# Selective-scan block: half-unit operand rows, stacked dt rows, new slot tables, and one state half multiplied on GpSimd

## The diff under test

- RM and LS hold one unit instead of two. The rows of x and B are loaded by half-units: the first half for the next unit ahead of the boundary, once the scan has used the old ones, the second half in the unit itself.
- The dt rows leave RM. They get a buffer of their own, DTR, in two copies, in which the rows of all 16 tokens of a half-unit are stacked on the partitions; SEL picks the token's. LS and RM then have 18 rows for each half of the state in place of 24.
- GpSimd computes V of the whole half 0 (512 columns), VectorE that of half 1 alone.
- TensorE makes U one token ahead, at the head of a slot, and DT behind Y instead of behind the slot's other steps; ScalarE makes the exponentials two tokens ahead.
- The tables of slots are remade, and SyncE's DMA work gets a table too. ScalarE's function tables are loaded by explicit instructions. A few operands are widened to 128 partitions; SZ and XD have three copies in place of four.

The diff, cut to its core:

```diff
-KEPT = 4
+KEPT, GATES = 4, 3
-NROW = NB * NROWB
+NROW = NB * NPROD
-POOL_COLS = 256
+AHEAD = 2
...
-POOL_LATE = {"w": 13, "xd0": 13, "xd1": 13, "r1_xb0": 14, "r1_xb1": 14, "cl0": 16, "cl1": 16, "lo_xb0": 17,
-             "lo_xb1": 17, "r1_dt0": 20, "r1_dt1": 20, "lo_dt0": 23, "lo_dt1": 25}
+POOL_LATE = {"w": 14, "xd0": 14, "xd1": 14, "r1_xb0": 14, "r1_xb1": 17, "cl0": 17, "cl1": 17, "lo_xb0": 18,
+             "lo_xb1": 18, "r1_dt": 21, "lo_dt": 25}
+SP_LATE = {"hi": 23, "mid": 26, "lo": 27, "hi_dt": 27, "mid_dt": 28, "lo_dt": 28, "rows0": 28, "decay0": 28,
+           "decay1": 29}
+SP_NEXT = {"rows1": 8}
...
-        RM = sb("RM", [128, 2, PH, Q, D], BF16)
-        LS = sb("LS", [128, 2, PH, Q, NB * N], BF16)
+        RM = sb("RM", [128, PH, Q, D], BF16)
+        LS = sb("LS", [128, PH, Q, NB * N], BF16)
+        DTR = sb("DTR", [128, 2, T2, G, D], BF16)
...
+            def load_decay(h):
+
+                def load(n, first=False):
+                    par = n % 2
+                    sp.wait_ge(rows_written[par][h], written_count(n))
...
+                    for i in range(PARTS):
+                        x = xs[par, NPROD + i, h].rearrange("(g b q) d -> b q g d", b=NB, q=Q)
+                        for b in range(NB):
+                            row = PARTS * b + i
+                            sp.dma_start(DTR[row:row + NB * PARTS * (Q - 1) + 1:NB * PARTS, par, h],
+                                         x[b]).then_inc(decay_rows[par][h], 16)
+                return load
+
+            def load_rows(h):
+
+                def load(n, first=False):
+                    par = n % 2
+                    sp.wait_ge(rows_written[par][h], written_count(n))
+                    if not first:
+
+                        sp.wait_ge(u_ready, HALVES * ((n - 1) * TU + (h + 1) * Q))
                     for e in range(HALVES):
                         for b in range(NB):
...
                 T = m * TU + t
-                pool.wait_ge(a_ready, A_CREDIT + HALVES * T + 1)
+                pool.wait_ge(a_ready, exps(T, 0))
                 pool.wait_ge(h_done, H_CREDIT + HALVES * (T - 1) + 1)
                 stand(pool, "pool")
-                cols = slice(0, POOL_COLS)
-                tt(V[:, 0, cols], AR[:, t % A_RING, 0, cols], HR[:, (t - 1) % H_RING, 0, cols],
-                   ALU.mult).then_inc(v_pool_done, 1)
+                tt(V[:, 0], AR[:, T % A_RING, 0], HR[:, (t - 1) % H_RING, 0], ALU.mult).then_inc(v_pool_done, 1)
...
-                    for e in range(HALVES):
-                        dve.wait_ge(a_ready, A_CREDIT + HALVES * T + e + 1)
-                        dve.wait_ge(h_done, H_CREDIT + HALVES * (T - 1) + e + 1)
-                        cols = slice(POOL_COLS if e == 0 else 0, PH * D)
-                        tt(V[:, e, cols], AR[:, t % A_RING, e, cols], HR[:, (t - 1) % H_RING, e, cols],
-                           ALU.mult).then_inc(v_done, 1)
+                    dve.wait_ge(a_ready, exps(T, 1))
+                    dve.wait_ge(h_done, H_CREDIT + HALVES * T)
+                    tt(V[:, 1], AR[:, T % A_RING, 1], HR[:, (t - 1) % H_RING, 1], ALU.mult).then_inc(v_done, 1)
...
             for m in range(UNITS):
                 for t in range(TU):
-                    if m or t:
-                        scan_u(m, t)
+                    scan_u(m * TU + t + 1)
                     if t:
                         scan_y(m, t - 1)
                     elif m:
                         scan_y(m - 1, TU - 1)
+                    for e in range(HALVES):
+                        scan_dt(m * TU + t + AHEAD + 1, e)
```

More of the change, by code:

```diff
@@ L42 @@
 PACK = XB + XW
-A_RING, H_RING = 4, 4
-POOL_COLS = 256
+H_RING = 4
+A_RING, U_RING = 4, 2
+AHEAD = 2
 LORA_ROWS = 4 * S
@@ L71 @@
 }
[L79 to L86, removed]
@@ new lines @@
+PE_HALF = {"yT": 17, "wo": 19, "hnT": 25, "s": 31}
+ACT_EARLY = {"embT": 24, "h0": 25}
+ACT_LATE = {"xnT": 0, "xm": 2, "cv0": 4, "silu": 7, "dtx": 8, "na": 9, "e": 11, "bc": 11, "xt": 11, "hi_xb": 12,
+            "ln": 13, "mid_xb": 17, "hi_dt": 17, "mid_dt": 22}
+ACT_BACK = {"store": 0, "yT": 4, "hnT": 11, "hid0": 16, "hid1": 16, "hid2": 18, "hid3": 18, "hid4": 19, "hid5": 20,
+            "hid6": 23, "hid7": 23, "gelu": 25}
+ACT_HALF = {"yT": 18, "hnT": 26}
+DVE_EARLY = {"st1": 26, "xa": 27, "st2": 27, "xn": 29}
@@ L104 @@
+POOL_FILL = {"cs1": 7, "cs2": 11, "cs3": 20, "cs0": 29}
+POOL_HALF = {"rs": 24, "h1b": 25}
+SP_LATE = {"hi": 23, "mid": 26, "lo": 27, "hi_dt": 27, "mid_dt": 28, "lo_dt": 28, "rows0": 28, "decay0": 28,
+           "decay1": 29}
+SP_NEXT = {"rows1": 8}
+LORA_SLOT = 12
 TAIL = {"yT": 1, "wo": 3, "hnT": 6, "s": 7}
-LEAD = [2, 2, 2, 2, 2, 2, 2, 2, 2, 2, 2, 2, 2, 2, 2, 2, 2, 2, 2, 2, 2, 2, 2, 3, 3, 2, 2, 2, 2, 2, 2, 2]
 def by_slot(slots, steps):
-    return {t: [steps[name] for name in steps if slots[name] == t] for t in sorted(set(slots.values()))}
+    return {t: [steps[name] for name in slots if slots[name] == t] for t in sorted(set(slots.values()))}
@@ L229, in build @@
         rows_written = [[sem(f"rows_written_{par}_{h}") for h in range(T2)] for par in ("even", "odd")]
-        rl_loaded = [[sem(f"rl_loaded_{par}_{h}") for h in range(T2)] for par in ("even", "odd")]
+        rl_loaded = [sem(f"rl_loaded_{h}") for h in range(T2)]
+        decay_rows = [[sem(f"decay_rows_{par}_{h}") for h in range(T2)] for par in ("even", "odd")]
+        dt_ready = sem("dt_ready")
         lora_rows_loaded = sem("lora_rows_loaded")
         out_stored = sem("out_stored")
-        dt_ready = sem("dt_ready")
         u_ready = sem("u_ready")
@@ L281, in rl_count, with exps, u_bank, by_g @@
         def rl_count(n):
-            return (n // 2 + 1) * (READS * 16)
+            return (n + 1) * (READS * 16)
+        def exps(T, e):
+            return HALVES * (T - 1) + e + 1
+        def u_bank(T, e):
+            return U[(HALVES * T + e) % U_RING]
+        def by_g(ap):
+            return ap.rearrange("p (g d) -> p g d", d=D)
         def stand(engine, me):
@@ L380, in _, with write_part, write @@
                 sp.dma_start(dst, src).then_inc(front_loaded, 16)
[L382 to L394, removed]
+            parts = {"hi": (0, HI, "act", "hi_xb"), "mid": (1, MID, "act", "mid_xb"), "lo": (2, LO, "pool", "lo_xb")}
+            def write_part(name):
+                i, part, e, step = parts[name]
+                def write(n, first=False):
+                    par = n % 2
+                    late(sp, None, n, first).after(e, step)
                     for h in range(T2):
@@ L402, in spread_operands, with write_decay, write @@
                                      ).then_inc(rows_written[par][h], 16)
-                for i, (part, e, step) in enumerate(parts_dt):
-                    c.after(e, step)
+                return write
+            def write_decay(i, part, e, step):
+                def write(n, first=False):
+                    par = n % 2
+                    late(sp, None, n, first).after(e, step)
                     for h in range(T2):
@@ L407, in spread_operands @@
                                      part[:, XB + h * D:XB + (h + 1) * D]).then_inc(rows_written[par][h], 16)
-                for h in range(T2):
+                return write
+            def load_decay(h):
+                def load(n, first=False):
+                    par = n % 2
                     sp.wait_ge(rows_written[par][h], written_count(n))
+                    if first:
+                        sp.wait_ge(zeroed_dve, 1)
+                    elif n > 1:
+                        sp.wait_ge(dt_ready, HALVES * (n - 1) * TU)
+                    for i in range(PARTS):
[5 more added lines that the diff above has]
+                return load
@@ L410, in spread_operands @@
+            def load_rows(h):
+                def load(n, first=False):
+                    par = n % 2
+                    sp.wait_ge(rows_written[par][h], written_count(n))
+                    if not first:
+                        sp.wait_ge(u_ready, HALVES * ((n - 1) * TU + (h + 1) * Q))
                     for e in range(HALVES):
                         for b in range(NB):
[L412 to L416, removed]
+                            row = row_tile(h, e) + NPROD * b
+                            for dst, src in ((RM, xs), (LS, bs)):
+                                x = src[par, 0:NPROD, h].rearrange("r (g b q) d -> b r g (q d)", b=NB, q=Q)[b]
+                                sp.dma_start(dst[row:row + NPROD].rearrange("r g q d -> r g (q d)"),
+                                             x[:, PH * e:PH * (e + 1)]).then_inc(rl_loaded[h], 16)
+                return load
@@ L430, in lora_rows @@
                                      HNP[q:q + Q * (S - 1) + 1:Q, h, r, :]).then_inc(lora_rows_loaded, 16)
[L432 to L436, removed]
+            steps = {name: write_part(name) for name in parts} | {
+                "hi_dt": write_decay(0, HI, "act", "hi_dt"),
```

(145 more changed lines are left out.)

109 lines of the change are left out of this document (53 added, 56 removed).

## The program it belongs to

```python
x_conv = jax.nn.silu(jnp.swapaxes(xc, 1, 2) + conv_b)
A = -jnp.exp(A_log)
dt = jax.nn.softplus(jnp.einsum('bsd,ed->bse', x_conv, W_dt) + b_dt)
Bm = jnp.einsum('bsd,nd->bsn', x_conv, W_B)
Cm = jnp.einsum('bsd,nd->bsn', x_conv, W_C)

def step(h, inp):
    dt_t, xc_t, B_t, C_t = inp
    A_bar = jnp.exp(A * dt_t[..., None])
    h = A_bar * h + xc_t[..., None] * B_t[:, None, :]
    y_t = jnp.einsum('bdn,bn->bd', h, C_t) + xc_t * Dp
    return (h, y_t)
...
y = jnp.swapaxes(ys, 0, 1) * jax.nn.silu(z)
```

## Where the time went without the edit

| | |
|---|---|
| time, median of 3 runs | 1012.71 us (1005.85 to 1014.15) |
| the profiled execution: span of the slowest core | 1007.9 us |
| spans of the eight cores in it | 986.3 to 1007.9 us |
| busy: TensorE / VectorE / ScalarE / GpSimd | 807.7 / 751.0 / 515.9 / 372.7 us |
| scan's adds HR (VectorE) | 327.0 us, 512 of 678 ns |
| scan's products V on VectorE | 332.7 us, 510 of 691 ns |
| scan's products V on GpSimd | 193.1 us, 255 of 757 ns |
| scan's U, DT and Y on TensorE | 147.3, 175.1 and 181.6 us |

### One profiled run, no edit

One profiled execution on the slowest core, in us unless ns is written; L12 is line 12 of the kernel. 1 busy time (PEld: TensorE's weight loads), 2 busy tenths in 40 slices (PEclk: granted clock), 3 DMA queues, 4 the chain that ended last, 5 costly groups with the idle time before them and its releaser, 6 DMA issues. The chain is left out here.

```text
span 1007.9 us, 15494 instructions; the slowest of 8 cores (986.3 to 1007.9 us)
## 1 busy us (share of the span) xinstructions
PE 807.7 (80%) x5042; PEld 359.4 (36%) x5042; DVE 751.0 (75%) x1325; ACT 515.9 (51%) x849; POOL 372.7 (37%) x490
## 2 busy tenths in 40 slices
PE   1515878397995999699995999598996999688998
PEld 1402312043442433344442433334343433323356
DVE  4125699497995989598895879689695999499961
ACT  1413565174762667265662577265563676254631
POOL 5221164135542364235442355236332364133310
PEclk9657667597997989897797889899697999889999
DMA  5171022500343012501242011601233012600000
GB/s 146 53 115 23 1 72 41 64 2 6 83 60 43 1 50 54 73 12 27 58 61 43 2 44 49 85 11 27 53 57 41 12 48 52 75 11 1 1 12 11
DMA packets 54659, 42.32 MB, mean 42 GB/s; under 512 B 24401, under 2 KB 50098, under 8 KB 52786
## 3 DMA queue, kind: packets, MB, share of 16 engines
q1 hardware_dynamic: 52194, 36.60, 20.8%
q10 hardware_dynamic: 1872, 4.20, 1.3%
q0 software_dynamic: 512, 0.53, 0.3%
HBM read 21.85 MB, written 19.40 MB: 41 GB/s over the span
## 5 line engine op out<-in xcount | busy, mean ns | idle before, releaser
L850 ACT ACTIVATE AR<-DT,ACOL 128x512 f32<-128x512 f32 x510 | 322.4, 686 | 386.7 <-PE DT L1325 384.5
L1080 DVE TENSOR_TENSOR HR<-V,U 128x512 f32<-128x512 f32 x512 | 327.0, 678 | 183.2 <-PE U L1336 163.5
L624 POOL TENSOR_TENSOR V<-AR,HR 128x256 f32<-128x256 f32 x255 | 193.1, 757 | 493.4 <-DVE HR L1080 410.9
L1072 DVE TENSOR_TENSOR V<-AR,HR 128x256 f32<-128x256 f32 x510 | 332.7, 691 | 0.0
L1325 PE MATMUL DT<-RM,SEL 128*128 128x512 bf16 x510 | 175.1, 422 | 79.5 <-issue 74.5
L1336 PE MATMUL U<-RM,LS 24*128 24x256 bf16 x1024 | 147.3, 293 | 68.8 <-DVE HR L1080 44.6
L1352 PE MATMUL Y<-HR,CS 128*32 128x256 f32 x2048 | 181.6, 430 | 0.9 <-DVE HR L1080 0.9
L1336 PEld LDWEIGHTS U<-RM,LS 24*128 24x128 bf16 x1024 | 41.1, 94 | 216.8 <-DVE HR L1080 127.6
L1325 PEld LDWEIGHTS DT<-RM,SEL 128*128 128x128 bf16 x510 | 41.8, 101 | 168.5 <-issue 118.7
L1296 PE MATMUL BA<-W,HH 128*128 128x256 f32 x240 | 65.6, 409 | 0.0
L1352 PEld LDWEIGHTS Y<-HR,CS 128*32 128x32 f32 x2048 | 42.0, 113 | 63.1 <-issue 61.7
(11 more groups left out here) (151 smaller groups left out, 796.2 us busy)
## 6 DMA issues: line engine op xcount, KB each, us to landing
RM<-rows_x SPq DMA_DIRECT2D x64, 192.0 KB
LS<-rows_b SPq DMA_DIRECT2D x64, 72.0 KB
rows_x<-HI SPq DMA_DIRECT2D x16, 192.0 KB, 2.3
rows_x<-MID SPq DMA_DIRECT2D x16, 192.0 KB, 2.3
rows_x<-LO SPq DMA_DIRECT2D x16, 192.0 KB, 2.3
W<-in_w ACTq DMA_DIRECT2D x2, 1024.0 KB, 9.5
rows_b<-HI SPq DMA_DIRECT2D x16, 96.0 KB, 2.1
rows_b<-MID SPq DMA_DIRECT2D x16, 96.0 KB, 2.2
```

The lines of the kernel that those rows point to most:

```text
L624: tt(V[:, 0, cols], AR[:, t % A_RING, 0, cols], HR[:, (t - 1) % H_RING, 0, cols], ALU.mult).then_inc(v_pool_done, 1)
L850: f(AR[:, t % A_RING, e], DT[e][:, :], ACT.Exp, scale=ACOL[:, 0:1]).then_inc(a_ready, 1)
L1072: tt(V[:, e, cols], AR[:, t % A_RING, e, cols], HR[:, (t - 1) % H_RING, e, cols], ALU.mult).then_inc(v_done, 1)
L1080: tt(HR[:, t % H_RING, e], V[:, e], U[e][:, :], ALU.add).then_inc(h_done, 1)
```

## Forecast, written ahead of the run

The prediction saw the kernel stopped for operand rows at seven unit boundaries, with TensorE and VectorE nearly full between. Gains of 70 and 35 us, 105 us, were shaded to 95 us: 918 us, range 870 to 970.

## Timing with the edit

The kernel now needs 8.3% less time.

| | median us | ratio to the kernel before | 95% interval |
|---|---|---|---|
| before | 1013.43 | 1 | |
| after | 925.55 (925.15 to 926.47) | 0.917 | 0.9116 to 0.9223 |

The change takes 87.9 us off by the medians, and about 84 us by the ratio. Ratios are taken over fast runs alone, those in which the cores of no die ran the whole execution at a lower granted clock, so they are not the quotients of the medians. The profiled execution after spans 923.4 us on its slowest core (915.1 to 923.4 us over the eight), against 1007.9 us. The first add of the scan starts at 73.7 us instead of 86.8 us, the last one at 895.2 us instead of 975.7 us.

A forecast was written before the change was run, and what follows sets the result against it.

The forecast's parts named there:

- The first term, the boundary: At seven unit boundaries, less waiting for operand rows: 7 us plus 3 us for the clock each, 70 us in all.
- The clock's share: At each unit boundary, the clock granted at 0.50 during and after the stop: 3 us of gain.
- The second term, VectorE's relief: In the scan, VectorE loses its 256-column product: 0.5 us in about a third of 32 slots, 35 us in all.
- The sum: Over the whole kernel, boundary and VectorE gains of 105 us, shaded to 95 us, giving 918 us.
- the 10 us taken off for GpSimd's background steps: In the scan's loop, where GpSimd's background steps now stand: the gain shaded from 105 to 95 us.
- The way to the other side: In slots with GpSimd background steps, late product, decay rows no sooner: 1030 us; chance of over 1% slower 0.10.

## Review

### Why the prediction was right in its time and wrong in a term

**The main cause.** The kernel is faster because the scan no longer stands still for its operand rows. Before, TensorE waited 74.5 us for them at the seven unit boundaries and 21.7 us at the start; after, 4.6 us for the decay rows and 8.9 us at the start, 82.7 us less together. Three runs show that this is the cause. In the kernel before, waiting by half-units and changing nothing else but the rows that DT reads gave 922.29 us, ratio 0.9172, as much as the whole change (0.917). With the same DT and the old waits it was 1012.86 us. And in the kernel after, the wait for the whole unit put back, where it is harsher than before, gave 1024.57 us. For this gain the kernel before needed no new buffers, tables or split: its loads already came in half-units; the wait asked for all of them, since DT was made from all 128 rows of the buffer.

**The first term, the boundary.** It forecast 70 us: 7 us off the stop and 3 us for the clock at each of seven boundaries. The mechanism was right and the size was low. The stop went almost wholly, since the decay rows, for which 3 us were left standing at each boundary, cost 4.6 us in all; that is 10 us a boundary (74.5 to 4.6 us). And the start was left out: the first unit waits for its rows too, and its wait fell by 12.8 us. The clock's share was real: of two kernels that differ in the waits alone, the one without the stops had 12.2 us less TensorE busy time in the mean of the eight cores, and 23.1 us less on the slowest, for the same matmuls; over seven boundaries and the start that is 1.5 to 3 us each. The waits with their clock were worth about 92 us there (ratio 1.0093 against 0.9172).

**The second term, VectorE's relief, had the wrong sign.** It forecast 35 us of gain because VectorE loses a product of 592 ns a step, with GpSimd's loop well inside the step. GpSimd's product was even shorter than the 1.5 us estimated, 1.27 us; what failed was the step from the row of a removed product to time won on VectorE. The whole product on GpSimd, made alone in the kernel before, cost 55.8 us (1060.97 us, ratio 1.0524). The reason is that the two engines' products lie at the same time and the one that starts second is held up. VectorE's product of 512 columns took 679 ns (median) with nothing of GpSimd's beside it and 1285 ns beside GpSimd's 1270 ns, which in the kernel after had always started first. So of the 571 ns that were handed over, 321 ns came back on the other product (811 to 1132 ns), and the step with nothing else on VectorE grew from 2.38 to 2.59 us. The row itself was misleading, too: in the kernel before, the removed product of 256 columns took 413 ns (median) where nothing of GpSimd's lay beside it and 657 ns where GpSimd's product did. With no product on GpSimd at all, the kernel after took 877.82 us, and each of VectorE's two products 719 ns: in this kernel the helper costs more than it gives. With the old split, the kernel after was about 2% faster (907.23 us).

The Trainium skill, "SBUF — State Buffer", section "Who interferes with whom", says that a VectorE instruction with two inputs in SBUF contends with a GpSimd instruction that reads SBUF, and that the one that issues second waits for the first. The trace agrees: VectorE's product, the later of the two, ends 0.55 us behind GpSimd's, a little less than the 0.68 us that it takes alone, and the adds, with one of their inputs in PSUM, take 676 to 679 ns in every run.

**The sum.** 918 us was forecast and 925.55 us measured, inside the range of 870 to 970 us, but by errors that cancel, which is luck: 13 to 22 us too little for the waits, 35 us of gain that was instead a loss, the 10 us taken off for GpSimd's background steps, and nothing counted for the new order and tables. By the runs the parts are: waits, 83 us when made alone and about 92 us like for like; the product on GpSimd, a loss of about 20 us (0.917 against 0.8955 of some 1010 us). So the remade order, tables and decay buffer give some 13 to 22 us back, an estimate from differences of runs, which takes the parts to add up and which no run isolated.

**The way to the other side** that the prediction named, GpSimd's product late behind its background steps, decay rows no sooner than before, and 1030 us, was right in one part: the product was a loss. Some of it is lateness. With the product alone in the kernel before, the adds stood idle 50.6 us for GpSimd in place of 18.6 us; in the kernel after it was 22.7 us, and 12.8 us with the old split. The rest is the hold-up of VectorE; no run parts the two. The rows came early enough to outweigh both.

### What to carry to other kernels

Where a wait covers several loads, look at what its first reader needs: waiting by the part, with no change to the transfers, took 83 us off a kernel of 1005 us. Before work is handed to GpSimd, compare the same VectorE instruction in the trace alone and with GpSimd beside it; where the two differ as here (679 and 1285 ns), the removed instruction's duration is no measure of the gain. And when a change has several parts, make each alone: here one part made the gain and another lost about a quarter of it, which the total hides.

### What the runs showed of the hardware that was not expected

- Which engine is held up goes by who starts first. In the kernel after GpSimd's product of 512 columns always did; it took 1256 to 1291 ns, and VectorE's carried the delay, from 672 ns at the least to 2342 ns at the most. With GpSimd's whole product put into the kernel before, VectorE's began first in 13 cases. In eight of them GpSimd's took about 1.7 us, and VectorE's 0.72 us in most. In the other five VectorE's had begun beside an earlier GpSimd instruction and lasted through that, the product and the steps behind it, 3.85 to 4.06 us.
- DT made from 24 rows of the array instead of 128 came with a lower granted clock: means of 0.74 to 0.77 on the eight cores with the old waits and 0.78 to 0.80 with half-unit waits, against 0.85 to 0.88 before, although TensorE was busy 82% of the span with the old waits and 88% with half-unit waits, and 80% before. The clock has two levels, 2.4 and 1.2 GHz, so more of the time was spent at the lower one; the time grew by 0.9% with the old waits. Why, no run shows.
